# Both halves of a slot tile's up-weights copied to a fixed place in a GNN and mixture-of-experts kernel

### Which function is being tuned?

```python
# x: 2048 x 256 tokens; 8 experts; w1: 256 x 1024, w2: 1024 x 256 per expert, float32
x = x + gnn(layernorm(x), adj)                 # mask @ x / deg, three linear maps, relu
h = layernorm(x)
top_v, top_i = top_k(softmax(h @ gate_w + gate_b), 2)
top_w = softmax(top_v)
for e in range(8):
    ce = sum(where(top_i == e, top_w, 0.0))
    hid = relu(h @ w1[e] + b1[e])
    out = out + ce[:, None] * (hid @ w2[e] + b2[e])
return x + out
```

### Which lines change?

The low half of a tile's up-weights is copied by a second DMA on the same queue, right behind the first and under the same semaphore, whose wait values double. Its place is the memory of XL. The two result buffers that lay there, yg and y32, move to the memory of hrow. SyncE's first copy now waits for all low halves (s_wlo) instead of all high ones. TensorE reads both halves at addresses known when the program is built; the down weights W2S keep an address from a register.

```diff
@@ -194,8 +194,10 @@
-        yg = XL_flat[:, 0:1024].bitcast(F32).rearrange("p (b d) -> p b d", b=2)
-        y32 = XL_flat[:, 1024:1536].bitcast(F32)
+        hr_flat = hrow[:].rearrange("p t d -> p (t d)")
+        yg = hr_flat[:, 0:2 * D].rearrange("p (b d) -> p b d", b=2)
+        y32 = hr_flat[:, 2 * D:3 * D]
+        w1l_now = XL_flat.rearrange("p (b k i) -> p b k i", b=2, k=KD)
@@ -348,12 +350,13 @@
-            sp.wait_ge(s_whi, NT)
+            sp.wait_ge(s_wlo, NT)
 
             def step(t, u, k, last_of_round=False):
                 e = sp.value_load(tile_expert[0:1, bass.ds(t, 1)], min_val=0, max_val=E - 1)
                 wait(sp, s_mm1[1], t - 1)
                 sp.dma_start(w1h_now[:, u], W1H[:, bass.ds(e, 1)].rearrange("p a k i -> p (a k) i")).then_inc(s_wnow[u], 16)
+                sp.dma_start(w1l_now[:, u], W1L[:, bass.ds(e, 1)].rearrange("p a k i -> p (a k) i")).then_inc(s_wnow[u], 16)
@@ -1062,7 +1065,7 @@
                     hi = w1h_now[:, u, kd, cols]
-                    lo = W1L[:, bass.ds(e, 1), kd, cols].rearrange("p a i -> p (a i)")
+                    lo = w1l_now[:, u, kd, cols]
@@ -1082,7 +1085,7 @@
-            pe.wait_ge(s_wnow[0], 16)
+            pe.wait_ge(s_wnow[0], 32)
@@ -1097,7 +1100,7 @@
-                        wait(pe, s_wnow[1 - u], 16 * (k + u + 1))
+                        wait(pe, s_wnow[1 - u], 32 * (k + u + 1))
```

### What does the profiler show before the change?

The page is one execution under the profiler, slowest core; times in us unless marked ns, Lnnn a source line. Parts: engine busy times, 40 slices in busy tenths (PEclk is TensorE's granted clock), DMA queues, the critical chain, the costliest instruction groups (busy, mean ns, idle before and its releaser), DMA issues.

```text
span 510.1 us, 12791 instructions
## 1 busy us (share of the span) xinstructions
PE 373.2 (73%) x3770; PEld 291.4 (57%) x3771; DVE 330.5 (65%) x977; ACT 216.3 (42%) x446; POOL 154.6 (30%) x186
## 2 busy tenths in 40 slices
PE   0359985774686585540199879989989989989980
PEld 0345564653575474430177667757767767767760
DVE  1766467857787766768246566666666667676761
ACT  1234565453453453441045444544545444545440
POOL 3210011311562532275103332223223323224332
PEclk9769997977797877775589999999999999999996
DMA  8922019765685774373434443453544434444410
GB/s 210 327 43 42 1 23 256 173 163 162 200 234 172 190 207 135 114 249 134 152 121 119 128 125 113 121 132 103 139 123 124 124 114 124 124 117 132 150 22 1
DMA packets 41093, 69.41 MB, mean 136 GB/s; under 512 B 5028, under 2 KB 30824, under 8 KB 40936
## 3 DMA queue, kind: packets, MB, share of 16 engines
q1 hardware_dynamic: 31608, 52.19, 30.2%
q0 software_dynamic: 9456, 16.86, 17.9%
HBM read 45.22 MB, written 12.67 MB: 113 GB/s over the span
## 4 chain that ended last, share of the span: by engine, by line
PE 30%; DMA 21%; DVE 19%; issue 9%; ACT 7%; SPq 4%; DVEq 4%; POOL 2%; ACTq 1%; POOLq 0%
DMA w_stage<-in_L_ffn_w_dram 11%; DMA XH<-W1H 6%; PE bank L1077 6%; PE bank L1066 3%; PE bank L1068 3%; PE bank L1067 3%; DVEq L863 3%; DMA W2S<-in_x_dram 3%; PE bank L1078 3%; ACT w_stage L541 2%; ACT W1H L500 2%; DVE w_stage L893 2%; DVE w_stage L895 2%; DVE W1L L638 2%; ACT W2S L500 2%
## 5 line engine op out<-in xcount | busy, mean ns | idle before, releaser
L541 ACT ACTIVATE w_stage<-bank,biasA,scaleA 128x128 f32<-128x128 f32 x312 | 117.2, 456 | 135.0 <-PE bank L1068 135.0
L1066 PE MATMUL bank<-maskT,XH 128*128 128x128 f16 x624 | 122.4, 221 | 12.2 <-issue 6.5
L1077 PE MATMUL bank<-W2S,w_stage 128*128 x312 | 118.4, 381 | 10.5 <-DVE w_stage L895 10.0
L1067 PE MATMUL bank<-maskT,XH 128*128 128x128 f16 x624 | 122.2, 221 | 0.0
L1068 PE MATMUL bank<-maskT,W1L 128*128 128x128 f16 x624 | 122.0, 221 | 0.0
L445 POOL DMA_INDIRECT out_dram<-XL,dst_now x39 | 63.2, 1621 | 173.5 <-DVE XL L880 140.7
L1066 PEld LDWEIGHTS bank<-maskT,XH 128*128 128x128 f16 x624 | 61.7, 99 | 49.1 <-issue 15.0
L1078 PE MATMUL bank<-W2S,w_stage 128*128 x312 | 85.0, 273 | 0.0
L927 PE MATMUL bank<-XH,maskT 128*128 128x257 f16 x256 | 70.7, 309 | 0.7 <-DVE W2S L624 0.7
L928 PE MATMUL bank<-XL,maskT 128*128 128x256 f16 x256 | 70.0, 306 | 0.0
L1067 PEld LDWEIGHTS bank<-maskT,XH 128*128 128x128 f16 x624 | 61.7, 99 | 2.7
(11 more groups left out here) (190 smaller groups left out, 644.4 us busy)
## 6 DMA issues: line engine op xcount, KB each, us to landing
XH<-W1H SPq DMA_DIRECT2D x39, 512.0 KB, 3.2
w_stage<-in_L_ffn_w_dram SPq DMA_DIRECT2D x16, 1024.0 KB, 6.4
adj_rows<-in_adj_dram POOLq DMA_DIRECT2D x16, 512.0 KB, 6.3
maskT<-hslots SPq DMA_DIRECT2D x39, 130.0 KB, 2.1
W2S<-in_x_dram SPq DMA_DIRECT2D x4, 512.0 KB, 12.7
x<-in_x_dram SPq DMA_DIRECT2D x16, 128.0 KB, 5.9
out_dram<-x SPq DMA_DIRECT2D x16, 128.0 KB, 4.9
hslots<-zeros SPq DMA_DIRECT2D x9, 130.0 KB, 2.1
```

The lines of the kernel that those rows point to most:

```text
L541: ins = act.activation(act32[:, c], src, ACT.Relu, scale=scaleA[:, bass.ds(e, 1)], bias=biasA[:, bass.ds(e, 1), c:c + 1].rearrange("p a c ...
L1066: pe.matmul(dst, hi, xgT[:, u, kd], start=(kd == 0), stop=False)
L1067: pe.matmul(dst, hi, xgT[:, u, KD + kd], start=False, stop=False)
L1077: pe.matmul(bank[5 + u][:], hid_h[:, u, c], both, start=(c == 0), stop=False)
```

### How long did it take before?

| | us |
|---|---|
| median of 3 runs | 510.65 |
| lowest, highest | 506.41, 511.75 |
| the profiled execution's own time | 511.89 |
| its span in the profile | 510.1 |
| TensorE matmul busy | 373.2 (73%) |
| VectorE busy | 330.5 (65%) |
| ScalarE busy | 216.3 (42%) |
| GpSimd busy | 154.6 (30%) |

### What was predicted before the run?

The prediction took a two-tile ring of waits through the copy as the bound, 6.75 us per tile against 6.2. Slot tiles add 18 us, the first pair 1.5, fixed addresses return 1: 529 us, range 515 to 545.

### Faster or slower?

Change in run time: +4.9%.

| | before | after |
|---|---|---|
| median, us | 511.2 (4 runs) | 534.38 (4 runs) |
| lowest, highest | 506.41, 513.14 | 531.57, 537.16 |
| ratio | | 1.0492, 95% interval 1.0438 to 1.0546 |
| span in the profile | 510.1 | 532.6 |
| instructions in the trace | 12791 | 12269 |

The change makes the kernel 4.9% slower. The trace has 522 instructions fewer although copies were added: the changed kernel with only the reads put back in place has 12893, which is 624 more, one for each of the 39 x 16 low-half matmuls.

What follows compares the result with a forecast made beforehand.

Steps and rivals of the forecast that it cites:

- The ring over two tiles: Slot-tile loop: copy 4.0, last group and ScalarE wake 0.8, then 4.8 and 2.5: 12.1 us per two tiles, 13.5 after.
- The pair's landing, 1.4 us later than a copy of 4.0: SyncE's queue: both copies land 1.4 us later than the single copy, whose flight in the chain was 3.96 us.
- Some tiles have slack, so 18 us instead of 21: Slot tiles: 0.55 us more for each of 38 tiles gives 21 us, lowered to 18 because some tiles have slack.
- The first pair, 1.5 us uncovered: Start of the slot tiles: the first pair of copies adds 1.5 us, which nothing covers.
- The fixed address, 1 us of gain: TensorE's low-half matmuls: a fixed address can only shorten sequencer gaps, much of them at loop turns; 1 us gained.
- The strongest other way: Second copy lands only 0.5 us behind the first, within most tiles' slack, and gaps shrink: near 504 us; over 1% faster: 0.06.

### Why was the prediction right in direction and size, and which terms were off?

The prediction was 529 us, 515 to 545, with slower at 0.80; measured were 534.4 us. The main cause: TensorE has to wait for a second 512 KB copy of every slot tile, which lands 5.2 us after the first copy's issue where the single copy took 3.2, in a ring of waits with too little slack for it. With the copy kept but its wait put one tile later, and the low half read in place, the kernel took 512.35 us against 511 to 513 before; with the copy and the wait kept and only the reads put back in place, 537.19. The mechanism was the forecast one. That the time per tile came out within 0.01 us of the forecast is in part luck: two of the terms were off and cancelled, as told below.

**The ring over two tiles.** The prediction said that copy, last up group, ScalarE, VectorE's gate value and SyncE's issue of the next copy form a ring, and that this ring would take 13.5 us for two tiles. This was right. The chain of waits of the changed kernel, 380 to 425 us (start us, us, what), shows one turn of it:

```profile
394.61 0.17 DVE gate L863
...
395.61 0.35 SPq L349
...
397.21 0.51 SPq L358
...
397.82 4.63 DMA XL<-W1L
402.50 0.23 PE bank L1069
...
404.00 0.29 ACTq L538
...
407.96 0.17 DVE gate L863
```

From gate value to gate value it is 13.35 us, 6.68 per tile: 2.60 to the issue (the row load and SyncE's register work lie in it), 5.24 until both copies, the pair, have landed, 5.51 through TensorE, ScalarE and VectorE. The prediction had 6.75. Over all tiles the pace is 6.74. Two runs tested the ring: with the load of the token rows moved from SyncE to ScalarE the kernel took 512.47 us, and with SyncE's order turned round, the row load behind the pair and for one tile ahead instead of two, 509.56, though both copies stayed and TensorE waited for both. Neither changes a byte or TensorE's wait; both let the copies be issued without a fresh gate value and a row load ahead of them. In the changed kernel about every second pair was issued 1.0 to 2.0 us after the up groups that it waits for had ended, in these two kernels every pair about 0.13 us after. This earlier issue and a quicker landing (4.2 instead of 5.2 us) came together and were not taken apart; as an estimate from the turn above, either takes about 1 us off the 13.35 and would nearly reach the 12.2 us that two tiles took before.

**The pair's landing, 1.4 us later than a copy of 4.0: both mis-sized, and they cancelled.** The 1.4 us were read from the queue's busy share, 30.9% of 180 us for 29 tiles, of which the copy was given 1.5 us. The median went from 3.2 to 5.2 us, 2.0 later. But the prediction put the 1.4 on a flight of 4.0 us, taken from one turn of the chain of waits, and that was not the usual flight before. The copies of the kernel before that start in its chain of waits between 300 and 480 us (start us, us, what):

```profile
335.81 4.00 DMA XH<-W1H
361.12 4.10 DMA XH<-W1H
385.79 4.18 DMA XH<-W1H
410.19 3.96 DMA XH<-W1H
```

These are among the 6 of 29 copies that took 3.9 to 4.2 us; the other 23 landed after 2.9 to 3.2 and are not in the chain. So 4.0 was 0.8 us more than the usual copy and 1.4 was 0.6 less than the usual delay, and their sum of 5.4 us came close to the 5.24 of the turn above. That is luck. The DMA view of the changed kernel, 382 to 390 us in slices of 0.2 us, shows where the rest of the 2.0 us comes from. The first row is the busy share of the 16 DMA engines in tenths, the second GB/s:

```profile
DMA  0000967000599999998999999999100003776200
GB/s 0 0 0 16 146 224 260 21 0 0 205 369 389 410 389 389 348 164 108 200 215 328 394 364 384 404 410 369 62 0 0 0 0 31 125 224 219 68 0 0
```

The pair runs from 384.0 to 387.8 us. In its middle, from 385.4 to 386.2, the engines stay at 8 or 9 tenths but the rate drops to 108 to 215 GB/s: GpSimd had issued its result transfer at 382.22, once VectorE had multiplied the rows by their gate value, and the gate value that VectorE had made at 380.70 had let SyncE go on. The view of these 0.8 us alone says whose packets they are (q0 is GpSimd's queue, q1 SyncE's; packets, MB, share):

```profile
q0 software_dynamic: 90, 0.09, 84.4%
q1 hardware_dynamic: 27, 0.05, 20.4%
```

The view in slices of the kernel with the row load behind the pair, 416 to 424 us:

```profile
DMA  0000000000999999898999988998998500000009
GB/s 0 0 0 0 0 0 0 0 0 0 410 389 430 369 389 430 307 492 369 389 369 410 430 98 72 123 108 160 206 233 218 161 5 0 0 0 0 0 0 430
```

Here both copies go through in 13 slices, 2.6 us or 1.3 us each, near 400 GB/s, and the result transfer comes behind them; the view of 418 to 420.6 us has SyncE's queue alone:

```profile
q1 hardware_dynamic: 269, 1.04, 101.5%
```

So about 1.3 us is the cost of the bytes, and the rest, about 0.7 us, fits the result transfer that runs between them; its queue took 13.2% of 180 us for 27 tiles, 0.9 us per tile. That part is read from these traces and not shown by a run: none left the result transfer out. The Trainium skill, "DMA: Bandwidth & Descriptors", section "Issuing engines are not separate DMA queues", says that transfers started by different engines run on the same 16 DMA engines and interleave, so that several issuers save issue time alone. By that rule a second queue for the row load could not be what helped, and the runs agree: 512.47 us with it, 509.56 without.

**Some tiles have slack, so 18 us instead of 21: wrong way.** The pace rose from 6.12 to 6.74 us, 23.8 us over 38 steps. The copy stood in 5 turns of the chain between 300 and 480 us before and in 14 after, so nearly every turn of the ring, two tiles long, now waits for it. The slack was real, but it had been counted already: as an estimate, with the usual copy of 3.2 us instead of 4.0 the forecast's ring of 12.1 us takes 11.3 against two tiles in 12.24, and with 2.0 us more it takes 13.3, again 1.1 more than two tiles took. Comparing the ring with the pace takes the slack off once, and the 3 us were taken off a second time. The prediction also took 6.2 us per tile for the pace before, from counting tiles in a window; the first and last copy issue give 6.12, and 6.75 against 6.12 would have been 24 us. Each of the two errors is 3 us; together they cover the 5 us by which 529 us fell short.

**The first pair, 1.5 us uncovered: right in size.** From the first issue to the first matmul it is 3.95 us before (249.38 to 253.33) and 5.37 after (248.12 to 253.49), 1.4 more. This execution issued its first copy 1.3 us sooner, so its first matmul came only 0.2 us later. The 23.8 us count from the first issue and so contain the 1.4.

**The fixed address, 1 us of gain: not seen.** With fixed reads and no second copy in the loop, the kernel took 511.3 us (0.9923 to 1.0015 of before). The gap at the turn of TensorE's loop fell from 1.16 to 0.70 us, five times in 180 us. Inside the loop's body the computed addresses cost nothing that a matmul waits for: the low-half matmuls stood idle 0.0 us in 180 before, and stand idle 0.0 with fixed addresses.

**The strongest other way**, that most of the flight is latency and the second copy lands only 0.5 us behind the first, fell: the pair landed 2.0 us later, and with 256 KB instead of 512 KB in the second copy the kernel took 523.52 us, half of the slowdown. Its premise was half right, as about 1.6 of the 2.9 us that the quickest copies take does not grow with the bytes; but the bytes of the second copy alone took 1.3 us, not 0.5.

### What carries over to other kernels?

Before adding a transfer behind one that an engine waits for, follow the ring that its issue belongs to (here VectorE's gate value, SyncE's row load, the copy) and compare it with the pace; the same bytes cost nothing when the issue did not hang on a fresh value, or the wait came a tile later. Take the flight of a transfer from its median as well as from the chain of waits, since the chain holds the longest flights. Look also at what else the releasing event starts: here the gate value led to the result transfer too, and that ran into the middle of the pair. Before removing an address from a register, look whether matmuls wait for the sequencer; here they did so only at loop turns, and removing it gave nothing that was measured.

### What was not expected of the hardware?

- A busy DMA engine is not a fast one: in the slices above the 16 engines are busy 80% of the time or more both at 400 GB/s, with the copies' 4 KB rows, and at 72 to 233 GB/s, with the result transfer and the row load, whose rows are 1 KB. The result transfer also adds to rows in HBM, and no run takes the size of the rows and the adding apart. Here a queue's share of time said little of when a transfer lands.
- The pair alone took 2.6 us for 1.05 MB and landed 4.2 us after its first issue; a single copy of half the size landed after 2.9. The difference is the 1.3 us of the bytes, so about 1.6 us of a copy's flight does not grow with its size (an estimate; the 2.6 us are read in one place). The quickest second copies agree: 3.5 us with 512 KB and 2.9 us with 256 KB, 0.6 us for 256 KB.
- With the wait for the second copy one tile later, SyncE's queue carried 34.65 MB in 180 us at the old kernel time, against 19.09 MB before, with no loss of time that was seen (512.35 us).
